# Row scores in twelve units of six products, layers 2 and 3 on two PSUM banks

## The edit

Beside layers 2 and 3 the row scores come in twelve units: for each group of four heads three units, of 6, 6 and 4 products, on banks 0 to 5 (three for each side). They stand at every eighth step in place of every sixth. The layers turn over banks 6 and 7, y over all of 4 to 7. The first unit of a sequence waits for layer 1's banks; the waits on products and maxima are counted anew. The first sequence's units stay as they were.

```diff
--- before.py
+++ after.py
@@ -39,8 +39,9 @@
 N_LAST = 3 * QT + 1
 MAXES = H * QT // 2
 SAFE_SQUARES = 1e34
-PAIRS = 2 * H
-UNITS = H
+FIRST_UNITS = H
+SPANS = ((0, 3), (3, 6), (6, 8))
+UNITS = NQUAD * len(SPANS)
 X2_CUT = 3 * P
 KB = 1024
 
@@ -217,7 +218,7 @@
             return ((layer - 2) * HT + m) * HT + k
 
 
-        UNIT_AT = {4 + 6 * u + 6 * (u // (UNITS // 2)): u for u in range(UNITS)}
+        UNIT_AT = {4 + 8 * u + 6 * (u // (UNITS // 2)): u for u in range(UNITS)}
         TURN_AT = {54: 0, 108: 1}
         GUARD_AT = {2: 0, 5: 1}
 
@@ -228,7 +229,21 @@
 
         def bank23(m):
 
-            return 4 + (m + 2) % 4
+            return 6 + m % 2
+
+        def bank_y(t):
+
+            return 4 + (t + 2) % 4
+
+        def units_of(b):
+
+            return UNITS if b else FIRST_UNITS
+
+        def after_units(engine, s, b, count, per_unit=1):
+
+            done = FIRST_UNITS + (b - 1) * UNITS if b else 0
+            if per_unit * done + count > 0:
+                engine.wait_ge(s, per_unit * done + count)
 
         def bank_qk(n):
 
@@ -277,9 +292,9 @@
                     if transposed:
                         after(sp, scoredT, b, n, back)
                     else:
-                        after(sp, scored, b, UNITS, back // 2)
+                        after_units(sp, scored, b, (group - 1) * units_of(b) // NQUAD)
                 elif transposed:
-                    after(sp, scored, b, UNITS, back // 2 + UNITS)
+                    after_units(sp, scored, b, (group + 3) * units_of(b) // NQUAD)
                 else:
                     after(sp, scoredT, b, n, back)
                 if group == 0 and not transposed:
@@ -641,8 +656,17 @@
 
             def row_max(b, unit, bank=0):
 
+                after_units(dve, scored, b, unit + 1)
+                if b:
+                    group, span = divmod(unit, len(SPANS))
+                    lo, hi = SPANS[span]
+                    for side in range(2):
+                        at = (group % 2 * 2 + side) * 2 * QT
+                        nc.vector.tensor_reduce(NEGM[:, group // 2, at + lo:at + hi],
+                                                PS[:, 3 * side:3 * side + hi - lo, :], AX.X, ALU.max,
+                                                negate=True).then_inc(maxed, 1)
+                    return
                 i, half = divmod(unit, 2)
-                after(dve, scored, b, UNITS, unit + 1)
                 for side in range(2):
                     h = i // 2 * QUAD + i % 2 + 2 * side
                     at = h % (H // 2) * QT + 2 * half
@@ -734,7 +758,7 @@
                         after(dve, x2_ready, b, QT, QT)
                         after(dve, out_stored, b, 16, 0)
                     after(dve, y_done, b, QT, t + 1 - QT * back)
-                    nc.vector.tensor_tensor(T1[:, t, :], PS[:, bank23(t), 0:D], S3[:], ALU.mult).then_inc(y_taken, 1)
+                    nc.vector.tensor_tensor(T1[:, t, :], PS[:, bank_y(t), 0:D], S3[:], ALU.mult).then_inc(y_taken, 1)
                     after(dve, y_taken, b, QT, t + 1 - QT * back)
                     nc.vector.tensor_tensor(X[:, t, :], X[:, t, :], T1[:, t, :], ALU.add).then_inc(last_step, 1)
                     after(dve, last_step, b, N_LAST, 2 * t + 1 - N_LAST * back)
@@ -807,7 +831,7 @@
             guard_v(0, 1)
             sum_squares(0)
             for half in range(2):
-                for unit in range(half * UNITS // 2, (half + 1) * UNITS // 2):
+                for unit in range(half * FIRST_UNITS // 2, (half + 1) * FIRST_UNITS // 2):
                     row_max(0, unit, START_BANKS[unit % 2])
                 split_max(0, half)
 
@@ -852,23 +876,33 @@
 
             def row_scores(b, unit, behind_turn=False, banks=(0,)):
 
-                i, half = divmod(unit, 2)
-                group, slot = i // 2, i % 2 * 2
-                if unit % (UNITS // NQUAD) == 0:
+                group = unit // (units_of(b) // NQUAD)
+                if unit % (units_of(b) // NQUAD) == 0:
                     after_stack(pe, b, group, False)
                 if unit == 0:
                     after(pe, qk_biased, b, 2 * DT, 2 * DT)
                     after(pe, v_taken, b, 1, 1)
+                    if b:
+                        after(pe, gate_done, b - 1, HT, HT)
+                        after(pe, up_done, b - 1, HT, HT)
                 elif unit >= len(banks):
-                    after(pe, maxed, b, PAIRS, 2 * (unit - len(banks) + 1))
+                    after_units(pe, maxed, b, 2 * (unit - len(banks) + 1), 2)
                 if behind_turn:
                     after(pe, max_split, b, 2, 1)
-                for n, qt in enumerate((2 * half, 2 * half + 1)):
+                if b:
+                    lo, hi = SPANS[unit % len(SPANS)]
+                    products = [divmod(n, QT) for n in range(lo, hi)]
+                    base, apart = 0, 3
+                else:
+                    i, half = divmod(unit, 2)
+                    products = [(i % 2, 2 * half), (i % 2, 2 * half + 1)]
+                    base, apart = banks[unit % len(banks)], 2
+                for n, (pair, qt) in enumerate(products):
                     for side in range(2):
                         rows = slice(side * SPLIT, (side + 1) * SPLIT)
-                        ins = nc.tensor.matmul(PS[:, banks[unit % len(banks)] + 2 * side + n, :],
-                                               ST[rows, group % 2, slot, 0, qt * P:(qt + 1) * P],
-                                               ST[rows, group % 2, slot + 1, 0, :],
+                        ins = nc.tensor.matmul(PS[:, base + apart * side + n, :],
+                                               ST[rows, group % 2, 2 * pair, 0, qt * P:(qt + 1) * P],
+                                               ST[rows, group % 2, 2 * pair + 1, 0, :],
                                                start=True, stop=True)
                 ins.then_inc(scored, 1)
 
@@ -880,7 +914,7 @@
             def turn_max(b, half, pairs):
 
 
-                after(pe, maxed, b, PAIRS, pairs)
+                after_units(pe, maxed, b, pairs, 2)
                 if half == 0:
                     after(pe, squares_summed, b, 1, 1)
                     nc.tensor.matmul(PS[0:1, 0, P:P + 1], QSUM1[:], ONESF[:], start=True, stop=True)
@@ -896,7 +930,7 @@
                         after(pe, exp_done, b, 2 * STEPS, 2 * s + pair - 1)
                     else:
                         after(pe, max_split, b, 2, 2)
-                        after(pe, maxed, b, PAIRS, PAIRS)
+                        after_units(pe, maxed, b, 2 * units_of(b), 2)
                     for j in (2 * pair, 2 * pair + 1):
                         ins = nc.tensor.matmul(PS[:, j, :], ST[0:ROWS, g % 2, j, 1, kt * P:(kt + 1) * P],
                                                ST[0:ROWS, g % 2, j, 0, :], start=True, stop=True)
@@ -957,7 +991,7 @@
                     if last:
                         return
                     if n in TURN_AT:
-                        turn_max(b + 1, TURN_AT[n], (TURN_AT[n] + 1) * H)
+                        turn_max(b + 1, TURN_AT[n], (TURN_AT[n] + 1) * UNITS)
                     if n in UNIT_AT:
                         row_scores(b + 1, UNIT_AT[n], behind_turn=UNIT_AT[n] == UNITS // 2)
 
@@ -1005,11 +1039,11 @@
                         (2, G1, (hidA_hi, hidA_lo, hidA_hif, hidA_lof)),
                         (3, G2, (hidC_hi, hidC_lo, hidC_hif, hidC_lof))):
                     for m in range(HT):
-                        if layer == 2 and m < 4:
-
-                            after(pe, (gate_done, up_done)[m % 2], b, HT, 7 + m // 2)
+                        if layer == 2 and m < 2:
+
+                            after(pe, (gate_done, up_done)[m % 2], b, HT, 7)
                         else:
-                            after(pe, gelu_done, b, 2 * HT, (layer - 2) * HT + m - 3)
+                            after(pe, gelu_done, b, 2 * HT, (layer - 2) * HT + m - 1)
                         product(PS[:, bank23(m), :], HT, lambda k: w[:, k, m * P:(m + 1) * P],
                                 lambda k: (hi[:, k, :], lo[:, k, :], hif[:, k, :], lof[:, k, :]),
                                 (layer - 2) * HT if m == 0 else None, ffn23, 4,
@@ -1018,8 +1052,8 @@
                     if not last and t * LAG % QT == 0:
                         scores_T(b + 1, t * LAG // QT)
                     tok = slice(t * P, (t + 1) * P)
-                    after(pe, gelu_done, b, 2 * HT, HT + 5 + t)
-                    product(PS[:, bank23(t), 0:D], HT, lambda k: W3[:, k, :],
+                    after(pe, gelu_done, b, 2 * HT, 2 * HT - 1 + min(t, 1))
+                    product(PS[:, bank_y(t), 0:D], HT, lambda k: W3[:, k, :],
                             lambda k: (hidA_hi[:, k, tok], hidA_lo[:, k, tok], hidA_hif[:, k, tok], hidA_lof[:, k, tok]),
                             2 * HT if t == 0 else None, y_done, 2, swapped=True)
 
@@ -1029,13 +1063,13 @@
             pe.wait_ge(consts_set, 5)
```

(10 more changed lines are left out.)

## What the kernel has to compute

```python
qk = jnp.einsum('bhqd,bhkd->bhqk', q, k)
qk = qk / jnp.float32(np.sqrt(s))
p = jax.nn.softmax(qk, axis=-1)
mask = jnp.triu(jnp.ones((s, s), dtype=p.dtype), k=0)
p = p * mask
z = jnp.einsum('bhqk,bhkd->bhqd', p, v)
...
h = jax.nn.silu(_tlin(x, w1_w, w1_s)) * _tlin(x, w2_w, w2_s)      # layer 1
h = jax.nn.gelu(_tlin(h, h1_w, h1_s), approximate=False)          # layer 2
h = jax.nn.gelu(_tlin(h, h2_w, h2_s), approximate=False)          # layer 3
return _tlin(h, w3_w, w3_s)                                       # y
```

## Where the time went without the edit

| | before |
|---|---|
| time, median of 3 | 1249.33 us (1249.23 to 1249.81) |
| profiled execution, its time | 1248.77 us |
| its span | 1246.7 us |
| PE busy | 1182.1 us, 95% |
| DVE busy | 789.5 us, 63% |
| ACT busy | 526.3 us, 42% |
| POOL busy | 590.7 us, 47% |
| mean granted TensorE clock | 0.974 |
| layer products (L984), four groups over layers 2 and 3 | 2048 of 391 to 407 ns |
| row score products (L869) | 512, 100.0 us busy |
| row maxima (L649) | 256 reductions of 1219 ns, 300.3 us busy |

### Profiler output for the unedited kernel

One profiled execution on the slowest core, in us unless ns is written; L12 is line 12 of the kernel. 1 busy time (PEld: TensorE's weight loads), 2 busy tenths in 40 slices (PEclk: granted clock), 3 DMA queues, 4 the chain that ended last, 5 costly groups with the idle time before them and its releaser, 6 DMA issues.

```text
span 1246.7 us, 18435 instructions
## 1 busy us (share of the span) xinstructions
PE 1182.1 (95%) x7430; PEld 810.6 (65%) x7430; DVE 789.5 (63%) x1191; ACT 526.3 (42%) x698; POOL 590.7 (47%) x502
## 2 busy tenths in 40 slices
PE   4369999999999999999999999999999999999997
PEld 2134666757676676847667476766768576675886
DVE  3657667477656686477764776566864777647412
ACT  5777411574127621375115741176212851156311
POOL 5957522465235642276324752255523763246432
PEclk8569999999999999999999999999999999999999
DMA  9972631425334343245324263343532453232000
GB/s 338 280 195 64 193 76 38 121 70 169 69 87 104 136 101 70 53 104 184 77 46 109 68 182 69 87 104 122 116 69 53 104 174 76 56 77 64 1 1 17
DMA packets 55451, 128.48 MB, mean 103 GB/s; under 512 B 4032, under 2 KB 15680, under 8 KB 53312
## 3 DMA queue, kind: packets, MB, share of 16 engines
q1 hardware_dynamic: 51008, 115.44, 36.1%
q10 hardware_dynamic: 4352, 11.80, 2.9%
HBM read 88.95 MB, written 38.27 MB: 102 GB/s over the span
## 4 chain that ended last, share of the span: by engine, by line
PE 88%; DMA 5%; issue 2%; POOL 2%; DVE 2%; SPq 1%; ACT 0%; POOLq 0%; DVEq 0%; ACTq 0%
PE PS L984 51%; PE PS L901 9%; PE PS L869 6%; PE PS L920 6%; PE PS L831 5%; PE PS L1070 3%; PE PS L927 3%; DMA stacks<-qk_rows 3%; PE PS L848 2%; PE PS L933 2%; DVE neg_max L649 1%; POOL diag_probs L438 1%; DMA stacks<-max_rows_d 1%; DMA qk_rows<-qk_lo 1%; PE PS L949 1%
## 5 line engine op out<-in xcount | busy, mean ns | idle before, releaser
L649 DVE TENSOR_REDUCE neg_max<-PS 128x2 f32<-128x1024 f32 x256 | 300.3, 1219 | 71.5 <-PE PS L869 71.5
L425 POOL TENSOR_TENSOR hidA_lo<-hidA_full,hidA_hi 128x512 fp32r<-128x512 f32 x128 | 174.2, 1361 | 252.4 <-DVE hidA_hi L798 194.5
L560 ACT ACTIVATE probsT<-PS 128x1024 f32<-128x1024 f32 x256 | 247.9, 1021 | 77.4 <-PE PS L901 77.3
L984 PE MATMUL PS<-hidA_hi,g 128*128 128x512 f32 x512 | 208.4, 407 | 0.0
L984 PE MATMUL PS<-hidC_hi,g 128*128 128x512 f32 x512 | 205.9, 402 | 0.0
L984 PE MATMUL PS<-hidA_lo,g 128*128 128x512 f32 x512 | 200.6, 392 | 0.0
L984 PE MATMUL PS<-hidC_lo,g 128*128 128x512 f32 x512 | 200.3, 391 | 0.0
L438 POOL TENSOR_TENSOR diag_probs<-probsT,mask 128x512 f32<-128x512 f32 x120 | 157.2, 1315 | 57.8 <-PE PS L984 31.1
L425 POOL TENSOR_TENSOR hidC_lo<-hidC_full,hidC_hi 128x512 fp32r<-128x512 f32 x64 | 82.4, 1288 | 200.5 <-DVE hidC_hi L798 200.5
L901 PE MATMUL PS<-stacks 66*128 66x512 f32 x512 | 151.5, 417 | 0.9 <-ACT probsT L560 0.6
L581 ACT ACTIVATE hidC_full<-PS,scales 128x512 f32<-128x512 f32 x64 | 44.1, 689 | 245.5 <-PE PS L984 245.5
(11 more groups left out here) (105 smaller groups left out, 1769.0 us busy)
## 6 DMA issues: line engine op xcount, KB each, us to landing
stacks<-qk_rows SPq DMA_DIRECT2D x64, 512.0 KB
stacks<-qk_rows SPq DMA_DIRECT2D x32, 1024.0 KB
qk_rows<-qk_hi SPq DMA_DIRECT2D x32, 512.0 KB, 3.7
qk_rows<-qk_lo SPq DMA_DIRECT2D x32, 512.0 KB, 5.6
xT_sb<-xT_dram SPq DMA_DIRECT2D x8, 512.0 KB, 4.2
raw_weights<-h1T_dram ACTq DMA_DIRECT2D x8, 512.0 KB, 9.6
raw_weights<-h2T_dram ACTq DMA_DIRECT2D x8, 512.0 KB, 8.8
x_tok<-x_dram SPq DMA_DIRECT2D x8, 512.0 KB, 5.7
```

Source lines behind the costliest of these rows:

```text
L425: nc.gpsimd.tensor_tensor(lo[:, m, :], full[:, m, :], hi[:, m, :], ALU.subtract).then_inc(lo_done, 1)
L560: nc.scalar.activation(PT[:, s % RING, 2 * pair:2 * pair + 2, :], PS[:, 2 * pair:2 * pair + 2, :], ACT.Exp, scale=SCALE).then_inc(exp_done, 1)
L649: nc.vector.tensor_reduce(NEGM[:, h // (H // 2), at:at + 2], PS[:, bank + 2 * side:bank + 2 * side + 2, :], AX.X, ALU.max, negate=True).th ...
L984: ins = nc.tensor.matmul(out, d if swapped else w, w if swapped else d, start=(k == 0 and part == 0), stop=(k == kts - 1 and part == 1))
```

## On the chip

Change in run time: -1.1%.

| | before | after |
|---|---|---|
| time, median | 1249.28 us (4 runs, 1248.97 to 1249.81) | 1234.72 us (4 runs, 1233.03 to 1237.96) |
| ratio | | 0.9886 (95% interval 0.9866 to 0.9907) |
| span of the profiled execution | 1246.7 us | 1231.2 us |
| layers 2 and 3 of one sequence | 74.02 us | 72.01 us |
| row score units beside them | 16 of 4 products | 8 of 6 and 4 of 4 |

A forecast was written before the change was run, and what follows sets the result against it. TensorE was taken to set the time, busy for 95% of the span; 28 fewer visits (4 x 7) at 0.40 us save 11.2 us from 1249.28 us. Predicted: 1238.0 us, range 1235.5 to 1242.0.

The forecast's parts named there:

- units are fewer, the score work is not: Beside layers 2 and 3: score products stay at 64 a batch, TensorE's visits fall from 16 to 12 in seven batches.
- a third pair of products inside a unit: In a six-product score unit on TensorE: the third pair adds only 0.23 us.
- the cost of a visit: TensorE entering and leaving a score unit: 0.40 us of the unit's 0.86; saved 4 x 7 x 0.40 = 11.2 us.
- follow one another without idle: TensorE beside layers 2 and 3: busy for 95% of the span, its products claimed to run without idle.
- the first unit's new wait: Unit 0 waits for layer 1's last multiply: claimed met, as that ends at 445.75 and the unit began at 445.92.
- VectorE keeps up: Three-bank reductions end 4.55 us behind a unit's start, next unit due at 4.77: slack 0.2 us.
- the banks: Layers 2 and 3: two layer banks suffice, as an activation has a whole product's time to free one.

The follow-up runs named there:

- the pair apart: Kernel after, with two spare 64-row products three steps behind each short unit, in the middle of the layer's products: 1255.62 us, ratio 1.0034 to the kernel before.

## Review

### Why the prediction was right about the visits and too small in its sum

**The main cause.** The kernel went from 1249.28 to 1234.72 us because TensorE leaves the layers' 128-row products for the 64-row score products 28 times less (four visits less in each of seven sequences), and each visit costs 0.43 us beyond its products. That cost was measured by itself: two spare 64-row products, added four times a sequence, cost 0.23 us a pair when they stood inside a short unit, and 0.66 us when they stood three steps behind it, all else equal. One spare 128-row product at that separate place cost 0.23 us, and the four products of 66 rows behind layer 3 take 0.93 us in both kernels, so it is the change to 64 rows and back that is paid, not the interruption.

**Right: units are fewer, the score work is not.** The forecast took a third pair of products inside a unit at 0.23 us. A six-product unit holds the layer's next product back to 0.89 us behind the unit's start, where four hold it to 0.66.

**Too small: the cost of a visit, the term that gave 11.2 us.** The forecast split the 3.62 us between two unit starts into twelve layer products of 0.23 and 0.86 for the unit, and took 0.40 of that for entering and leaving. Its 0.23 is the mean of ten distances just behind a unit, and these are longer than elsewhere: layers 2 and 3 of the last sequence, which have no units, stand at 58.02 / 256 = 0.2267 us a product. Sum up all distances from the product ahead of a visit to the seventh behind it, less 0.2267 for each layer product, and a visit of four products holds the layer back by 0.89 us, one of six by 1.12 and a lone pair by 0.66. That is 0.43 to 0.44 for the visit and 0.23 for each pair. The 112 visits of four before cost 99.9 us; the 56 of six and 28 of four after cost 87.5. The difference is 12.4 us, 1.2 more than forecast.

**Wrong: that beside layers 2 and 3 the products "follow one another without idle", and so that the visits are the whole sum.** Before the change, TensorE waited at the eighth step of layer 2's first output for the last low part from GpSimd: landed at 448.12 us, product at 448.17 with 0.33 and 0.34 us around it in place of 0.23 each. The first unit's third pair fills that wait, so there it costs nothing on balance. With the short unit put first the wait came back and layers 2 and 3 of the third sequence took 72.24 us in place of 72.01; over the seven sequences it is 1.5 us. The forecast took this boundary only for a possible cost (the first unit's new wait for layer 1's last multiply, which indeed cost nothing) and put the wait that a longer unit would fill at nothing. Busy time and the list of waits hide such a wait; the starts of the products behind the first unit show it.

**The sum.** Layers 2 and 3 of the seven sequences fell by 14.0 us: 12.4 from the visits, 1.5 from the filled wait and 0.1 in other distances. The median's 14.6 us holds 0.6 us more than these stages, which is within the scatter of the attention stages.

**Right: VectorE keeps up.** Forecast were maxima that end 4.55 us behind a six-product unit's start, with the next unit due at 4.77. They ended at 4.43 and it came at 4.76. The three-bank reduction takes 1753 ns where one and a half times 1219 would be 1829, so wider reductions take VectorE a little less time than forecast.

**Right: the banks.** Layers on two banks with everything else as before took 1249.91 us beside 1249.41 on the same chip.

**The range.** From 1235.5 to 1242.0 it was laid about 11 us of gain. With the 1.5 us of the filled wait the forecast would have been 1236.5, and with the visits' 1.2 us as well 1235.3. The runs of after spread from 1233.03 to 1237.96, so that a low end at 1235.5 left no room for this scatter either.

### What to carry to other kernels

Pairs of 64-row products put into a stream of 128-row products pay for every entry and exit on top of their number: gather them into as few visits as the banks and the reader's time allow. Price a visit as the distance between the products on either side, less the plain distance times the products, and take the plain distance where no visit is near. Where an inserted piece grows, look also at which wait behind it will be filled; up to the length of that wait the piece was free here. Judge such changes by the distance of product starts in one stage, since busy time with modelled ends shows neither a short wait nor a switch.

### What the runs showed that was not expected

- A wait of TensorE that ends just in time costs more than its length: with the low part landed 0.05 us ahead of the product's start, the two distances around it summed to 0.67 us in place of 0.46. They have the same look (a product of 0.50 us, then 0.34 us) as the return from a unit.
- The return from a visit is paid for some way on. The first distance behind it is 0.34 us. Behind a unit of six, or the lone spare pair, the second to fifth distances are 0.236, 0.228, 0.232 and 0.231 us, behind a unit of four the second to seventh are 0.228 to 0.236, and then they are 0.227. VectorE's reductions beside them are not the cause: the distances from the eighth on are 0.227 us with a reduction under way and without, the third to fifth are as long behind the spare pair with no reduction running, and behind the spare 128-row product at the same place they are 0.227 from the first. Why they are longer stays open.
- One kernel's times spread differently from one chip session to another: the kernel before within 0.9 us in four runs, and from 1247.37 to 1259.35 us in 28 others, while a stage's length in the trace repeats to 0.05 us. The time goes largely with the mean granted clock: with the pair apart, 1252.47 us at 0.974 and 1264.21 us at 0.966.
